# Transposed rows, biased sums and uneven routing batches in a GNN plus mixture-of-experts kernel

## The edit

In layer 2, where each tile of `xn_d` is turned anyway, the turned tile is also stored to `xT_d`, and `x + bo` is made on VectorE from a loaded tile of `x` and stored to `xb_d`. The x1 stage loads these instead of `xn_d` and `x`, so each tile has one turn of 128x256 less, half the copy out of PSUM, and one addition of VectorE less; `x1` is written in place over `t0s`, and `beta` is added later, by VectorE in seven large additions ahead of the experts. One row serves both scatters (`yk` goes): it carries the token and the first expert's number, and the expert stage works out from them whether the row is a first or a second choice. The seven batches of seven tiles become nine of 3, 4, 7, 7, 7, 7, 7, 4 and 3. The running sum within a batch leaves VectorE and is done by further matmuls in `rank_mm`, which comes one step earlier in the pipeline (a lag of 7 for 8), as do the places (8 for 9).

```diff
+BT = (0, 3, 7, 14, 21, 28, 35, 42, 46, 49)
+NBT = len(BT) - 1
+XB = 3
...
+            def x_in(u):
+                b = u % XB
+                if u >= XB:
+                    sp.wait_ge(s_xbs[b], 16 * (u // XB))
+                sp.dma_start(xbb[b], rows(x, u)).then_inc(s_xl[b], 16)
+
+            def turned_out(u):
+                sp.wait_ge(s_m_xT, u + 1)
+                sp.dma_start(rows(xT_d, u), xT[u % 2].rearrange("p a q -> p (a q)")).then_inc(s_xst2[u % 2], 16)
+
+            def x_out(u):
+                sp.wait_ge(s_xb, u + 1)
+                sp.dma_start(rows(xb_d, u), xbb[u % XB]).then_inc(s_xbs[u % XB], 16)
...
                     u = turn_at(i, p)
-                    if u is not None and u + 2 < T:
-                        sp.wait_ge(s_m_tp, u + 1)
-                        xn_load(u + 2, u % 2)
+                    if u is not None:
+                        if u + 2 < T:
+                            sp.wait_ge(s_m_tp, u + 1)
+                            xn_load(u + 2, u % 2)
+                        x_in(u)
+                        if u >= 1:
+                            turned_out(u - 1)
...
+                sp.dma_start(xnT[b].rearrange("p a q -> p (a q)"), rows(xT_d, u)).then_inc(s_d_in[b], 16)
                 if u >= XR:
                     sp.wait_ge(s_d_x1, u - XR + 1)
-                sp.dma_start(xin[b], rows(x, u)).then_inc(s_d_in[b], 16)
+                sp.dma_start(xin[b], rows(xb_d, u)).then_inc(s_d_in[b], 16)
...
-            def keep(u):
-                pool.wait_ge(s_d_x1, u + 1)
-                pool.tensor_tensor(t0s[:, u * D:(u + 1) * D], x1s[u % XR], bet, ALU.add).then_inc(s_kept, 1)
-
-            def scatter(u):
-                pool.wait_ge(s_r_turn, u // CT + 1)
-                pool.wait_ge(s_d_y, u + 1)
-                for k, row in enumerate((y3[:, u, :], yk[:, u % YR, :])):
-                    pool.indirect_dma_start(ys_d, bass.IndirectOffsetOnAxis(
-                        ap=pidx[u // CT % YB][:, u % CT, k:k + 1], axis=0), row, None,
-                        bounds_check=X * REG - 1, oob_is_err=False).then_inc(s_sc[u % YR], 16)
-
-            pool.wait_ge(s_acc2, 1)
-            for v in range(T + 16):
-                if 0 <= v - 1 < T:
-                    keep(v - 1)
-                if v - 16 >= 0:
-                    scatter(v - 16)
-            for b in range(YR):
-                pool.wait_ge(s_sc[b], 32 * len(range(b, T, YR)))
+            for c in range(NBT):
+                pool.wait_ge(s_r_turn, c + 1)
+                for u in range(BT[c], BT[c + 1]):
+                    pool.wait_ge(s_d_y, u + 1)
+                    for k in range(2):
+                        pool.indirect_dma_start(ys_d, bass.IndirectOffsetOnAxis(ap=pidx[:, u, k:k + 1], axis=0), y3[:, u, :],
+                                                None, bounds_check=X * REG - 1, oob_is_err=False).then_inc(s_sc, 16)
+            pool.wait_ge(s_sc, 32 * T)
...
                 wait_from(act, s_m_mm, u - 1)
+                if u >= 2:
+                    act.wait_ge(s_xst2[u % 2], 16 * (u // 2))
...
             def norm_y(u):
                 act.wait_ge(s_d_rs, u + 1)
-                if u >= YR:
-                    act.wait_ge(s_sc[u % YR], 32 * (u // YR))
-                f = fr[u % XR]
-                for to in (y3[:, u, 0:D], yk[:, u % YR, 0:D]):
-                    ins = act.activation(to, x1s[u % XR], ACT.Identity, bias=f[:, 3:4], scale=f[:, 2:3])
-                ins.then_inc(s_d_y, 1)
+                act.activation(y3[:, u, 0:D], t0s[:, u * D:(u + 1) * D], ACT.Identity, bias=dnb[:, u:u + 1],
+                               scale=drs[:, u:u + 1]).then_inc(s_d_y, 1)
...
             def turn_in(u):
+                if u >= 2:
+                    pe.wait_ge(s_d_oT, u - 1)
+                transpose(bank[u % 2], t0s[:, u * D:(u + 1) * D], s_d_tp)
+
+            def x1_mm(u):
                 b = u % XR
                 pe.wait_ge(s_d_in[b], 32 * (u // XR + 1))
                 if u >= 2:
-                    pe.wait_ge(s_d_oT, u - 1)
-                transpose(bank[u % 2], t0s[:, u * D:(u + 1) * D])
-                transpose(bank[u % 2][:, D:2 * D], xnr[b], s_d_tp)
-
-            def x1_mm(u):
-                pe.wait_ge(s_d_oT, u + 1)
-                if u >= 2:
                     pe.wait_ge(s_d_x1, u - 1)
-                xt = xT4[u % 2].rearrange("p (a q) -> p a q", a=4)
                 to = bank[2 + u % 2][:, 0:D]
                 for a in range(2):
-                    pe.matmul(to, xt[:, a, :], w12[:, a, :], start=a == 0, stop=False)
+                    pe.matmul(to, xnT[b][:, a, :], mixm[:, a, :], start=a == 0, stop=False)
+                pe.wait_ge(s_d_oT, u + 1)
                 for a in range(2):
-                    ins = pe.matmul(to, xt[:, 2 + a, :], mixm[:, a, :], start=False, stop=a == 1)
...
                 pe.wait_ge(s_r_mask, c + 1)
                 if c >= 1:
                     pe.wait_ge(s_r_turn, c)
-                to = bank[7][:, 0:CT * X]
-                pe.matmul(to, tri[:], mask.rearrange("p q e -> p (q e)"), start=True, stop=False)
-                pe.matmul(to, ones[:], msq.rearrange("p q e -> p (q e)"), start=False, stop=True
-                          ).then_inc(s_r_mm, 1)
+                n = BT[c + 1] - BT[c]
+                to = bank[7][:, 0:n * X]
+                pe.matmul(to, tri[:], mask[:, 0:n, :].rearrange("p q e -> p (q e)"), start=True, stop=False)
+                for q in range(n - 1):
+                    pe.matmul(to[:, (q + 1) * X:].rearrange("p (q e) -> p q e", e=X), ones[:],
+                              mask[:, q, :].unsqueeze(1).broadcast_to([P, n - 1 - q, X]), start=False, stop=False)
+                pe.matmul(to.rearrange("p (q e) -> p q e", e=X), ones[:],
+                          mrow[c % 2].unsqueeze(1).broadcast_to([P, n, X]), start=False, stop=True).then_inc(s_r_mm, 1)
+
+            def at_end(v, lag):
+
+                return batch_of(v - lag) if 0 <= v - lag < T and v - lag + 1 in BT else None
 
...
             for v in range(T + 8):
-                if v - 8 >= 0 and (v - 8) % CT == CT - 1:
-                    rank_mm((v - 8) // CT)
+                if at_end(v, 7) is not None:
+                    rank_mm(at_end(v, 7))
...
+                a = xbb[u % XB]
+                dve.wait_ge(s_xl[u % XB], 16 * (u // XB + 1))
+                dve.tensor_tensor(a, a, bo_s, ALU.add).then_inc(s_xb, 1)
...
             def x1_rows(u):
                 b = u % XR
+                a = t0s[:, u * D:(u + 1) * D]
                 dve.wait_ge(s_d_mm, u + 1)
-                dve.wait_ge(s_d_in[b], 32 * (u // XR + 1))
-                if u >= XR:
-                    dve.wait_ge(s_d_y, u - XR + 1)
-                    dve.wait_ge(s_kept, u - XR + 1)
-                link(dve.tensor_tensor(x1s[b], bank[2 + u % 2][:, 0:D], xin[b], ALU.add))
-                dve.tensor_tensor(x1s[b], x1s[b], bo_s, ALU.add).then_inc(s_d_x1, 1)
+                dve.tensor_tensor(a, bank[2 + u % 2][:, 0:D], xin[b], ALU.add).then_inc(s_d_x1, 1)
                 dve.wait_ge(s_d_x1, u + 1)
-                link(dve.bn_stats(st6, x1s[b]))
-                link(dve.bn_aggr(fmv[b], st6))
-                dve.tensor_scalar(fr[b][:, 0:1], fmv[b][:, 1:2], EPS, None, ALU.add).then_inc(s_d_var, 1)
+                link(dve.bn_stats(st6, a))
+                link(dve.bn_aggr(dmv[:, u, :], st6))
+                dve.tensor_scalar(dvar[:, u:u + 1], dmv[:, u, 1:2], EPS, None, ALU.add).then_inc(s_d_var, 1)
...
             def count(c):
 
-                link(dve.tensor_tensor(mask, ohx[:, 0], ohx[:, 1], ALU.add))
-                link(dve.tensor_copy(msq[:, 0, :], mrow))
-                for q in range(1, CT):
-                    link(dve.tensor_tensor(msq[:, q, :], msq[:, q - 1, :], mask[:, q - 1, :], ALU.add))
-                dve.tensor_tensor(mrow, msq[:, CT - 1, :], mask[:, CT - 1, :], ALU.add).then_inc(s_r_mask, 1)
+                n = BT[c + 1] - BT[c]
+                wait_from(dve, s_r_mm, c)
+                link(dve.tensor_tensor(mask[:, 0:n], ohx[:, 0, 0:n], ohx[:, 1, 0:n], ALU.add))
+                link(dve.tensor_reduce(msum, mask[:, 0:n].rearrange("p q e -> p e q"), AX.X, ALU.add))
+                dve.tensor_tensor(mrow[(c + 1) % 2], mrow[c % 2], msum, ALU.add).then_inc(s_r_mask, 1)
 
...
             def places_of(c):
 
-                if c >= YB:
-                    for u in range(c * CT, (c + 1) * CT):
-                        dve.wait_ge(s_sc[u % YR], 32 * (u // YR))
-                dve.tensor_scalar(yk[:, c % YB * CT:(c % YB + 1) * CT, D], tok[:, c * CT:(c + 1) * CT], float(NP), None,
-                                  ALU.add)
+                n = BT[c + 1] - BT[c]
                 dve.wait_ge(s_r_mm, c + 1)
-                rk = bank[7][:, 0:CT * X].rearrange("p (q e) -> p q e", e=X)
-                link(dve.tensor_tensor(rank, rk, over_tiles(eoff), ALU.add))
+                rk = bank[7][:, 0:n * X].rearrange("p (q e) -> p q e", e=X)
```

(176 more changed lines are left out.)

13 lines of the change are left out of this document (5 added, 8 removed).

## What the kernel has to compute

```python
xn = layernorm(x)
h  = segment_sum((xn @ W1)[src] * edge_weight, dst)        # layer 1 of the graph network
g  = segment_sum((h @ W2)[src] * edge_weight, dst)         # layer 2
q, k, v = split_heads(xn @ wq.T), ln(split_heads(xn @ wk.T)), ln(split_heads(xn @ wv.T))
m  = merge(q @ (k.T @ v / S)) @ wo.T + bo                  # linear attention, 4 heads
x1 = x + g + m
y  = layernorm(x1)
top2, idx = top_k(y @ gate_w + gate_b, 2)                  # 16 experts
z  = y + sum_k softmax(top2)_k * expert[idx_k](y)          # relu(y @ w1 + b1) @ w2 + b2
out = x1 + layernorm(z) * gamma + beta
```

## Baseline

| what | value |
|---|---|
| time, median of 3 runs | 3136.27 us |
| the profiled execution's span | 3139.8 us |
| PE / DVE / ACT / POOL busy over the span | 86% / 44% / 43% / 61% |
| 2400 to 2440 us: PE, DVE, ACT, POOL busy | 30.41, 29.42, 18.77, 16.28 of 40 us |
| 2480 to 2520 us: PE, DVE, ACT, POOL busy | 30.68, 31.04, 19.49, 27.55 of 40 us |
| 2000 to 2200 us (layer 2): PE, DVE, POOL busy | 173.54, 54.92, 152.15 of 200 us |
| 2000 to 2200 us: DMA share, rate | 0.60, 183 GB/s |

### Profiler output for the unedited kernel

The page is one execution under the profiler, slowest core; times in us unless marked ns, Lnnn a source line. Parts: engine busy times, 40 slices in busy tenths (PEclk is TensorE's granted clock), DMA queues, the critical chain, the costliest instruction groups (busy, mean ns, idle before and its releaser), DMA issues. The chain is left out here.

```text
span 3139.8 us, 47974 instructions
## 1 busy us (share of the span) xinstructions
PE 2688.8 (86%) x14412; PEld 1985.4 (63%) x14413; DVE 1375.2 (44%) x3748; ACT 1361.7 (43%) x2953; POOL 1909.9 (61%) x2005
## 2 busy tenths in 40 slices
PE   0999999999999999898888888888977748999950
PEld 0576666666676676665565565555656738889940
DVE  7656656556555655432222223222216751111138
ACT  4887888888888885000000000000004523434422
POOL 1766666666666666377777777777762672222236
PEclk6999999999999999999999899998989979999975
DMA  7455455455455455766566666656542454454365
GB/s 237 140 175 173 135 177 174 136 174 174 139 168 178 140 168 184 247 194 184 181 187 185 187 183 181 184 181 187 182 131 73 134 181 134 154 153 147 115 192 165
DMA packets 268416, 527.05 MB, mean 168 GB/s; under 512 B 58823, under 2 KB 155086, under 8 KB 268096
## 3 DMA queue, kind: packets, MB, share of 16 engines
q0 software_dynamic: 88848, 240.99, 25.5%
q1 hardware_dynamic: 155312, 259.08, 25.3%
q10 hardware_dynamic: 24064, 24.62, 2.5%
HBM read 394.15 MB, written 131.79 MB: 168 GB/s over the span
## 5 line engine op out<-in xcount | busy, mean ns | idle before, releaser
L731 POOL DMA_INDIRECT pa<-xn_d,srcs x816 | 785.4, 963 | 385.6 <-issue 212.1
L731 POOL DMA_INDIRECT pa<-h_d,srcs x544 | 526.5, 968 | 195.7 <-issue 162.1
L1031 PE MATMUL bank<-t1s,pa 128*128 128x256 f32 x2450 | 612.5, 406 | 0.7 <-DVE scr L1283 0.7
L1031 PE MATMUL bank<-t0s,pa 128*128 128x256 f32 x2450 | 556.0, 383 | 7.3 <-DVE pa L1436 7.1
L1031 PEld LDWEIGHTS bank<-t1s,pa 128*128 128x128 f32 x2450 | 492.1, 206 | 104.3 <-issue 33.1
L1031 PEld LDWEIGHTS bank<-t0s,pa 128*128 128x128 f32 x2450 | 459.4, 190 | 103.4 <-issue 42.8
L1019 PE MATMUL bank<-build 128*128 128x343 f32 x1500 | 467.0, 459 | 63.3 <-DVE build L1418 61.0
L1436 DVE TENSOR_TENSOR pa<-bank,pa 128x343 f32 x750 | 372.1, 511 | 270.2 <-ACT pa L842 126.0
L837 ACT ACTIVATE build<-build,ones 128x343 f32<-128x343 f32 x750 | 436.4, 582 | 24.4
L835 ACT ACTIVATE build<-build,tabs 128x343 f32<-128x343 f32 x750 | 425.1, 567 | 33.0 <-issue 27.4
L1019 PEld LDWEIGHTS bank<-build 128*128 128x128 f32 x1500 | 277.2, 190 | 229.7 <-issue 95.4
(11 more groups left out here) (259 smaller groups left out, 2594.6 us busy)
## 6 DMA issues: line engine op xcount, KB each, us to landing
slab_d<-pa SPq DMA_DIRECT2D x175, 448.0 KB, 5.6
pa<-slab_d SPq DMA_DIRECT2D x175, 448.0 KB, 3.6
pa<-in_w ACTq DMA_DIRECT2D x32, 512.0 KB
pa<-in_w SPq DMA_DIRECT2D x32, 512.0 KB, 3.7
pa<-ys_d SPq DMA_DIRECT2D x109, 130.0 KB
pa<-xn_d,srcs POOLq DMA_INDIRECT x816
pa<-eo_d SPq DMA_DIRECT2D x49, 256.0 KB, 4.3
pa<-h_d,srcs POOLq DMA_INDIRECT x544
```

Of the source, the lines that this page charges most:

```text
L731: pool.indirect_dma_start(gath2[b * QT + j], None, table, bass.IndirectOffsetOnAxis(ap=srcs[:, n:n + 1], axis=0)).then_inc(s_g[b], 16)
L1031: ins = pe.matmul(app[i % 2][:, 0:D], slab3[:, s, :], table[:, s * D:(s + 1) * D], start=s == 0, stop=s == T - 1)
```

## On the chip

About level: a run takes 0.38% more time than it did.

The changed kernel takes 3148.23 us (median of 5 runs, 3145.74 to 3153.81) against 3136.27 us before: a ratio of 1.0038, 95% interval 1.0027 to 1.0049. It is slower by 12 us where 21 us less were forecast. The profiled executions span 3145.1 us after and 3139.8 us before, 5.3 us apart where the medians are 12 us apart.

What follows compares the result with a forecast made beforehand. The expert stage waits for the last scatter, set by the x1 loop, paced by a chain through TensorE, ScalarE and VectorE, and the tail. Loop -18, tail -5 and layer 2 +2 give -21 us: 3115 us, range 3088 to 3132.

Steps and rivals of the forecast that it cites:

- The cheaper tile: x1 loop: the chain through TensorE, ScalarE and VectorE becomes 0.7 us shorter per tile, 34 us for 49 tiles.
- What is given back: x1 loop: TensorE waits for the count at the place matmuls; five full batches and the small ones cost about 16 us.
- the 3.6 us: Place matmuls on TensorE: eight instead of two in a full batch, two passes of 0.30 us each, 3.6 us more.
- The tail: Last tile to last scatter: the last 14 rows take 36 us and about 2 for places, against 42; saves about 5 us.
- Layer 2: Layer 2: three new transfers of 128 KB and an addition of 0.42 us per tile cost 2 us.
- The rival named for a slower kernel: Layer 2: added loads and stores hold up gathers by 25 us, loop unchanged, giving 3155 us; slower had 0.05.

## Looking back

### Why the prediction was wrong

**The main cause.** A batch of up to seven tiles gets its rows' places in two parts: VectorE counts, and matmuls on TensorE (`rank_mm`, the place matmuls) work the places out. In the changed kernel these matmuls stand on TensorE directly behind the count and ahead of the next tile's work. TensorE waits 4.43 us there in a full batch, its clock falls to 0.50, and VectorE, which must have the next tile's x1 product, then stands still for 7.85 us. With these matmuls moved behind the same step's products, and nothing else, the kernel takes 3113.16 us, ratio 0.9906 to the kernel before, where the change as made has 1.0038; the x1 loop, from the first to the last x1 addition, falls from 192.0 to 152.5 us. The mirror agrees: in the old kernel, its two place matmuls moved one step earlier make the time 3172.89 us against 3138.55 (ratio 1.0099) and the loop 210.7 us against 182.7.

**The cheaper tile came close.** The prediction assumed that the chain becomes 0.7 us shorter for each tile, 34 us for 49. Ahead of the first batch a tile took 3.18 us before (additions of beta at 2368.34 and, ten tiles on, 2400.13). Between batches it takes 2.56 us now (x1 additions at 2449.08, 2451.64, 2454.21), and as much ahead of the first one (2376.80, 2379.36, 2381.93): 0.62 us less, 30 us in 48 steps.

**What is given back is the term that failed.** The prediction said that the place matmuls stand only one step behind the count and hold up the next tile, which is what happened, but it priced this at 16 us, and the loop, which was to become 18 us shorter, became 9 us longer. What the loop takes beyond its plain pace was 182.7 - 48 x 3.18 = 30 us before; it is 192.0 - 48 x 2.56 = 69 us now. So 39 us are given back, more than the 30 us gained. With the place matmuls moved it is 152.5 - 48 x 2.56 = 30 us, as before the change.

The 16 us hold nothing for the wait. They are less than five times the 3.6 us that the prediction put on a full batch's added matmuls, and that figure was too large: it added up the durations of single matmuls, but these overlap: the two of 0.30 us each that follow the old count take 0.39 us together. From the start of the first to the end of the last, the two old place matmuls take 0.70 us (2436.84 to 2437.54) and the eight new ones 2.03 us where TensorE hardly waits (2452.54 to 2454.57), 1.3 us more. Putting the sums back on VectorE, with two place matmuls at the same spot, made the loop only 7.3 us shorter. The wait could have been estimated by following one batch through the engines in order: after the x1 product of one tile VectorE still has that tile's sums, the second choice and the count to do, and with the place matmuls in front TensorE can do nothing of the next tile until then.

**Half clock makes the wait dearer.** In the changed kernel's profile the granted clock is 1.00 ahead of the wait and 0.50 behind it, the lower of the two levels (1.2 and 2.4 GHz). The eight matmuls, timed up to the next instruction, take 3.54 us in place of the 1.87 us they take when moved behind the products, and the turns and the x1 product behind them, up to the start of the gate product, take 4.27 us (2465.06 to 2469.33) in place of 2.17 (2454.41 to 2456.58). That is 3.8 us of VectorE's 7.85 in this batch. The prediction had no term for it. The kernel before has such a stretch too, with a mean clock of 0.59 from 2438.2 to 2442.0 us, but stays at 1.00 around its place matmuls at 2465.25. The Trainium skill, page TensorE: Matmul & The Clock Gate, section What's actually happening, says that the default state of the clock is the throttled one and that activity releases it. The trace agrees: 1.00, then 0.50 after the idle stretch, then 1.00 again from 2470 us. How much of the 39 us the clock makes up by itself is not shown, as no run holds it fixed.

**The tail.** From the last tile to the end of the last scatter 38 us were forecast, for 43 before (2549.97 to 2592.80); the saving was put at 5 us, though the prediction's own figures, 42 and 38, give 4. It took 44.6 us (2558.71 to 2603.28), so nothing was saved. The prediction left the seven large additions of beta out of the sum: beside them a scatter's issue takes 1.63 us, once 2.40, in place of 0.97, in seven scatters. In the kernel without these additions the last scatters are back at 0.97 us, and the tail is 39.2 us (2560.96 to 2600.17), which is the forecast figure within about a us. The additions of beta thus make 5.4 us of the miss; the time of the whole kernel, 3147.89 us without them, doesn't resolve it.

**Layer 2.** The forecast 2 us can't be told from no cost. In the profiled executions the stretch from the first layer's last index load to the second layer's last gather took 1096 us before (1253.68 to 2349.86) and 1099 us after (1252.50 to 2351.79), but 1100 us in the old kernel with its place matmuls moved, whose layer 2 is the old one (1252.63 to 2352.70), and 1099 to 1103 us in the three variants of the changed kernel. The rival named for a slower kernel, gathers held up by 25 us, did not come about; the kernel is slower by another way.

### What to carry to other kernels

In a software pipeline whose engines run in order, the distance between a small result and its user is part of the design: before a step is moved closer, follow one period through all engines and see what stands in the queue behind the wait. A small piece of side work goes behind the step's main products: here its wait fell from 4.43 to 0.17 us there, and the loop from 192.0 to 152.5 us. Where the plain step becomes faster (2.56 for 3.18 us here), a wait of the same length weighs more, so the old lags are worth checking again; that is an argument, which no run here tests alone.

### What was not expected of the hardware

- The large additions of beta on VectorE, whose inputs both lie in SBUF, hold up GpSimd's issue of scatters. Seven additions of 128x1792 take 13.64 us together, 1.95 us each, and the scatters beside them start every 1.93 to 1.94 us instead of every 1.28: one scatter for one addition. Without the additions the last eleven scatters take 0.97 us each. The Trainium skill, page SBUF — State Buffer, section Who interferes with whom, says that a VectorE instruction with two SBUF inputs contends with a GpSimd instruction that reads SBUF, through a read interface that they share; the pace of one for one agrees with it, if issuing a scatter reads SBUF. The scatters' indices lie there, but no run here varies where they or the additions' inputs lie, so the mechanism is not shown.
- After a wait of 4.43 us on TensorE the matmuls ran at half clock for about 8 us (0.50 from 2461.5 to 2470 us). By the comparison above that makes 3.8 us of VectorE's wait of 7.85 us; the rest is the order of the work. With a wait of 0.17 us at the same matmuls the clock stayed at 1.00.
